# Last image of a non-local block: the split of the probabilities made in pairs of tiles on ScalarE and VectorE

### Which function is being tuned?

```python
g_x     = maxpool2(conv1x1(x, g_w, g_b))          # (16, 1024, 128) after transpose
theta_x = conv1x1(x, theta_w, theta_b)            # (16, 4096, 128) after transpose
phi_x   = maxpool2(conv1x1(x, phi_w, phi_b))      # (16, 128, 1024)
f = einsum('bni,bis->bns', theta_x, phi_x)        # (16, 4096, 1024)
f_div_C = softmax(f, axis=1)                      # over the 4096 pixels
y = einsum('bns,bsi->bni', f_div_C, g_x)          # (16, 4096, 128)
wy = conv1x1(y, W_w, W_b)                         # back to 256 channels
wy = batch norm of wy over images and pixels (batch statistics, eps 1e-5)
return wy + x                                     # x: (16, 256, 64, 64) f32
```

### What was edited?

For the last image the split is made on two tiles at once, 128x1024 elements. The rounded copies of column block 0 are made by VectorE as before, those of the other blocks by ScalarE, and all remainders by VectorE; GpSimd has no more work in this stage. Three pairs are in flight: two in the ring and a third in `phi_hi` and `phi_lo`, which nobody reads after the last score. A pair is rewritten once the products of the third pair before it are done. SyncE's loads wait for VectorE's count alone.

```diff
+        LAST_LO = (B - 1) * (K * NDVE)
+
         def wait_p_lo(eng, v, k, j):
-            if j in POOL_J:
+            if last_image(v):
+                eng.wait_ge(p_lo_dve, LAST_LO + (k * J + 2 * (j // 2) + 2))
+            elif j in POOL_J:
                 wait(eng, p_lo_pool, blk(v, k) * NPOOL + (POOL_J.index(j) + 1))
...
+        def end_pair(k, j):
+            p = (k * J + j) // 2 % 3
+            if p == 2:
+                return tuple(t[:, :].rearrange("p (h n) -> p h n", h=2) for t in (phi_hi, phi_lo))
+            return ring_hi[:, 2 * p:2 * p + 2, :], ring_lo[:, 2 * p:2 * p + 2, :]
+
+        def wait_end_pair_free(eng, k, j):
+            eng.wait_ge(f_mm, tile(B, 0, 0))
+            eng.wait_ge(y_mm, tile(B - 1, k, j) - min(4, k * J + j))
+
+        def probs(v, k, j):
+            if last_image(v):
+                hi, lo = end_pair(k, j)
+                return hi[:, j % 2, :], lo[:, j % 2, :]
+            return ring_hi[:, slot(j), :], ring_lo[:, slot(j), :]
...
@@ SyncE, loads of the output pass
-                sp.wait_ge(p_lo_pool, (blk(B - 1, n) + 1) * NPOOL)
-                sp.wait_ge(p_lo_dve, (blk(B - 1, n) + 1) * NDVE)
+                sp.wait_ge(p_lo_dve, LAST_LO + (n + 1) * J)
...
@@ TensorE, attend
-                split_product(y_bank(v, k), [(gn_hi[:, j, :], gn_lo[:, j, :], ring_hi[:, s, :], ring_lo[:, s, :])],
+                split_product(y_bank(v, k), [(gn_hi[:, j, :], gn_lo[:, j, :], *probs(v, k, j))],
...
@@ ScalarE
+            def end_exp_hi(k, j):
+                wait_end_pair_free(act, k, j)
+                nc.scalar.activation(end_pair(k, j)[0], exp_pair(k, j), ACT.Identity).then_inc(p_hi_made, 2)
...
-                            if k2 < K and (k2 > 0 or (j2 >= 4 and not last_image(v))):
+                            if last_image(v):
+                                if j % 2 == 0 and 0 < k2 < K:
+                                    end_exp_hi(k2, j2)
+                            elif k2 < K and (k2 > 0 or j2 >= 4):
                                 exp_hi(v, k2, j2)
...
@@ VectorE
+            def end_exp_lo(k, j):
+                dve.wait_ge(p_hi_made, tile(B - 1, k, j) + 2)
+                hi, lo = end_pair(k, j)
+                nc.vector.tensor_tensor(lo, exp_pair(k, j), f32(hi), ALU.subtract).then_inc(p_lo_dve, 2)
...
-                            if k2 == k and not (k == 0 and last_image(v)):
+                            if last_image(v):
+                                if j2 % 2 == 0 and 0 < k2 < K:
+                                    end_exp_lo(k2, j2)
+                            elif k2 == k:
                                 exp_lo(v, k2, j2)
...
-                for j in js:
-                    dve.wait_ge(y_mm, tile(B - 1, 0, j) - (3 if part else j))
-                    nc.vector.tensor_copy(ring_hi[:, slot(j), :], exp_tile(0, j)).then_inc(p_hi_made, 1)
-                for j in js:
-                    exp_lo(B - 1, 0, j)
+                for j in js[::2]:
+                    wait_end_pair_free(dve, 0, j)
+                    nc.vector.tensor_copy(end_pair(0, j)[0], exp_pair(0, j)).then_inc(p_hi_made, 2)
+                for j in js[::2]:
+                    end_exp_lo(0, j)
                 softmax_factors(B - 1, part)
...
@@ GpSimd
             main(B - 1, B - 2)
-            main(None, B - 1)
```

More of the change, by code:

```diff
@@ L297, in exp_tile, with exp_pair @@
             return scores[:, j, k * NB:(k + 1) * NB]
+        def exp_pair(k, j):
+            return scores[:, j:j + 2, k * NB:(k + 1) * NB]
         def first_image(b):
@@ L496, in attend @@
                 wait_p_lo(pe, v, k, j)
-                s = slot(j)
-                split_product(y_bank(v, k), [(gn_hi[:, j, :], gn_lo[:, j, :], ring_hi[:, s, :], ring_lo[:, s, :])],
+                split_product(y_bank(v, k), [(gn_hi[:, j, :], gn_lo[:, j, :], *probs(v, k, j))],
                               j == 0, j == J - 1).then_inc(y_mm, 1)
@@ L632, in exp_hi @@
                 if k == 0 and j < 4:
[L634 to L638, removed]
+                    if slot(j) < 2:
+                        wait(act, g_mm, blk(v + 1, K - 1))
                     else:
-                        wait(act, y_mm, tile(v, 0, j) - 3)
+                        wait(act, theta_mm, blk(v + 1, 2))
                 else:
@@ L1034, in main @@
                                 theta_lo(b, k + 1)
-                            if k < K - 1:
+                            if k < K - 1 and not last_image(v):
                                 exp_lo(v, k + 1, 0)
```

### What did one profiled run look like?

The page is one execution under the profiler, slowest core; times in us unless marked ns, Lnnn a source line. Parts: engine busy times, 40 slices in busy tenths (PEclk is TensorE's granted clock), DMA queues, the critical chain, the costliest instruction groups (busy, mean ns, idle before and its releaser), DMA issues. The chain is left out here.

```text
span 2671.1 us, 40555 instructions
## 1 busy us (share of the span) xinstructions
PE 2393.5 (90%) x10378; PEld 1887.9 (71%) x10378; DVE 2121.7 (79%) x4165; ACT 1775.3 (66%) x2833; POOL 1269.7 (48%) x932
## 2 busy tenths in 40 slices
PE   8999999999999999999999999999999988666665
PEld 6777777777777777777777777777777766444443
DVE  7888888888888888888888888888888876665555
ACT  1767676758586767676767767676767687665554
POOL 4455555655555555555555555555655546000000
PEclk9999999999999999999999999999999999988777
DMA  3213131212122121212121213121212117899999
GB/s 113 94 44 99 40 103 40 87 56 71 60 71 71 55 76 59 83 55 81 46 91 51 87 43 99 44 99 40 95 48 79 60 52 235 294 405 406 404 403 368
DMA packets 167444, 321.13 MB, mean 120 GB/s; under 512 B 11744, under 2 KB 12384, under 8 KB 167264
## 3 DMA queue, kind: packets, MB, share of 16 engines
q1 hardware_dynamic: 114272, 218.79, 23.7%
q10 hardware_dynamic: 52992, 100.68, 10.0%
HBM read 218.76 MB, written 100.66 MB: 120 GB/s over the span
## 5 line engine op out<-in xcount | busy, mean ns | idle before, releaser
L1177 POOL TENSOR_TENSOR ring_lo<-scores,ring_hi 128x512 fp32r<-128x512 f32 x512 | 720.8, 1408 | 569.6 <-ACT ring_hi L643 552.5
L643 ACT ACTIVATE ring_hi<-scores 128x512 fp32r<-128x512 f32 x1016 | 612.2, 623 | 285.7 <-PE ty_ps L429 269.3
L909 DVE TENSOR_SCALAR_CACHE_REDUCE scores<-f_ps 128x512 f32<-128x512 f32 x1024 | 682.5, 683 | 117.3 <-POOL ring_lo L1177 88.3
L916 DVE TENSOR_TENSOR ring_lo<-scores,ring_hi 128x512 fp32r<-128x512 f32 x512 | 526.7, 1029 | 101.7 <-ACT ring_hi L643 98.5
L625 ACT ACTIVATE scores<-scores,neg_max 128x2048 f32<-128x2048 f32 x256 | 511.2, 1997 | 12.4 <-ACT y L674 8.7
L427 PE MATMUL f_ps<-th_hi,phi_lo 128*128 128x512 f32 x992 | 404.5, 408 | 69.2 <-DVE th_lo L899 43.6
L427 PE MATMUL ty_ps<-ring_hi,gn_lo 128*128 128x512 f32 x1024 | 420.7, 411 | 26.1 <-DVE gn_lo L960 13.6
L428 PE MATMUL ty_ps<-ring_lo,gn_hi 128*128 128x512 f32 x1024 | 403.2, 394 | 0.0
L429 PE MATMUL ty_ps<-ring_hi,gn_hi 128*128 128x512 f32 x1024 | 402.7, 393 | 0.0
L1165 POOL TENSOR_TENSOR xm_lo<-x_raw,xm_hi 128x512 fp32r<-128x512 f32 x192 | 250.7, 1306 | 296.8 <-ACT xm_hi L653 296.8
L429 PE MATMUL f_ps<-th_hi,phi_hi 128*128 128x512 f32 x992 | 388.9, 392 | 0.0
(11 more groups left out here) (141 smaller groups left out, 4014.8 us busy)
## 6 DMA issues: line engine op xcount, KB each, us to landing
x_raw<-x_dram SPq DMA_DIRECT2D x194, 512.0 KB, 3.5
scores<-x_dram SPq DMA_DIRECT2D x126, 512.0 KB, 15.6
out_dram<-scores ACTq DMA_DIRECT2D x126, 512.0 KB, 8.4
y_dram<-y ACTq DMA_DIRECT2D x128, 256.0 KB, 2.0
scores<-y_dram SPq DMA_DIRECT2D x62, 512.0 KB, 15.9
x_raw<-x_dram SPq DMA_DIRECT2D x64, 256.0 KB, 3.0
out_dram<-x_raw ACTq DMA_DIRECT2D x2, 512.0 KB, 8.2
x_raw<-y_dram SPq DMA_DIRECT2D x1, 512.0 KB, 4.2
```

Source lines behind the costliest of these rows:

```text
L643: nc.scalar.activation(ring_hi[:, slot(j), :], exp_tile(k, j), ACT.Identity).then_inc(p_hi_made, 1)
L909: nc.vector.tensor_scalar(exp_tile(k, j), f_ps[:, j % 4, :], 1.0, None, ALU.mult, ALU.max, accum_out=block_max[:, j, k:k + 1]).then_inc(f_ ...
L916: nc.vector.tensor_tensor(ring_lo[:, slot(j), :], exp_tile(k, j), f32(ring_hi[:, slot(j), :]), ALU.subtract).then_inc(p_lo_dve, 1)
L1177: nc.gpsimd.tensor_tensor(ring_lo[:, slot(j), :], exp_tile(k, j), f32(ring_hi[:, slot(j), :]), ALU.subtract).then_inc(p_lo_pool, 1)
```

### How fast was the old version?

| | |
|---|---|
| time, median of 3 | 2676.08 us (2673.42 to 2677.57) |
| profiled execution, its time | 2672.91 us |
| its span in the trace | 2671.1 us |
| busy share: PE, DVE, ACT, POOL | 90%, 79%, 66%, 48% |
| DMA queues, share of 16 engines | loads 23.7%, stores 10.0% |
| last image's products alone | from 2201.7 us; last copy of y starts at 2274.05 us |
| output pass | first scaling at 2285.03 us, to the end |

### What happened to the run time?

Change in run time: -0.18%.

The changed kernel took 2669.97 us (median of 20 runs, 2665.51 to 2675.26), the kernel before 2675.05 us in its 20 runs: a ratio of 0.9982, 95% interval 0.9975 to 0.9988, or 5.1 us less. The forecast was 2670.5 us.

A forecast was written before the change was run, and what follows sets the result against it. In the last image's products it took waits, mostly for GpSimd's remainders, as the bound, not TensorE. Terms of 1.8, twice 1.1, nothing and four times 0.4 made 5.6 us off, giving 2670.5 us, range 2666 to 2676.

The forecast's parts named there:

- The sum and the time: Last image's products: block 0 1.8, blocks 1 and 2 1.1 each, block 3 nothing, blocks 4 to 7 0.4 each: 5.6 us off.
- Block 0: Last image's first block: the third place lets VectorE round tiles 4 to 7 early; of a 4.4 us wait about 1.8 goes.
- GpSimd's remainders come last: Last image's later blocks: 8.06 us each against TensorE's 6.7, the 1.4 us surplus mostly GpSimd's; blocks 1 and 2 lose 1.1 each.
- VectorE can carry all remainders: Last image's products: all remainders on VectorE take 4 x 1.22 = 4.9 us a block, under TensorE's 6.7.
- The store of y takes some of it back: Last image's later blocks: copies of y wait for the previous block's store, so blocks 4 to 7 lose only 0.4 us each.
- The earlier start carries to the end: Output pass, bound by DMA after a hole between stages: an earlier start carries to the end almost in full.
- The strongest way to the other side: Blocks 3 to 7: earlier loads delay y's stores, 9 us each, end at 2679 us; chance of slower 0.05.

### Why was the prediction right, and where a term was off?

**The main cause.** The change takes 4.7 us out of the last image's products (5.1 us of the kernel's median), by two parts that add up. The third place in phi's space lets VectorE round tiles 4 and 5 of block 0 without waiting for a product, so tile 4's products begin 8.15 us after the first and not 9.80; alone it shortened the stretch up to the first copy of y from 15.86 to 13.33 us (at least 0.66 us of this is TensorE's clock, which rose earlier in that execution) and left the rest as it was. Giving GpSimd's remainders to VectorE shortened the seven later blocks from 56.45 to 53.93 us, alone, and left the first stretch as it was. Both together, without any pair, made 13.18 and 53.80 us, and 0.9982 of the time before; the whole change made 13.67 and 53.95 us, and 0.9982 as well. Each part alone changed the time by less than its interval (0.9996, 0.9987 to 1.0005, and 0.9994, 0.9985 to 1.0003), so the division between the two rests on the traces.

**The sum and the time.** The forecast added up 5.6 us off the stage, and 4.69 us came; from a time before of 2676.08 us this made 2670.5 us, and 2669.97 us was measured. That the time was hit to 0.5 us is in part luck: the median before was 2675.05 us in 20 runs, and the median fell by 5.1 us, 0.4 more than the stage in the two profiles.

**Block 0 (forecast 1.8 us less).** Right in mechanism but for one detail, and 2.19 us in size. The forecast had VectorE round tiles 4 to 7 before the first products are done; only tiles 4 and 5 were, and the rounding of tiles 6 and 7 waited 1.71 us for the products of tiles 0 and 1. It was still early enough. Tile 4's start gave 1.65 us; the rest came after it, as ScalarE had block 1's first two pairs rounded and stood ready when block 0 ended, 0.67 us after the start of its last matmul, where before it was still rounding and copied after 1.20 us. In the changed kernel VectorE has tiles 4 to 7 ready when ScalarE's last exponential ends, and waits 0.33 us for it, so ScalarE now sets this start.

**GpSimd's remainders come last, a surplus of 1.4 us in every block (forecast 1.1 us less in blocks 1 and 2 each).** This is the term that was mis-sized: the two blocks gave 1.24 us and -0.39 us, 0.85 instead of 2.2, and 0.94 us (0.63 and 0.31) with GpSimd's remainders given to VectorE and nothing else changed. The average of 8.06 us hid what else the blocks wait for. The stall of 1.36 us at the end of block 1 was put down to a remainder of GpSimd's, but ScalarE's rounding, late behind a table load of 1.28 us, came before that remainder; with the remainders on VectorE alone a stall of 1.23 us stayed in its place. Block 3's stalls of 0.49 and 0.40 us became one of 0.57, block 4's (0.80 for VectorE and 0.45 for GpSimd) one of 0.41. The rest came from smaller delays of 0.1 to 0.3 us between matmuls at GpSimd's tiles: from one Gram group on TensorE to the next, block 2 took 7.07 us before, with no stall over 0.3 us for a remainder, and 6.60 us with the remainders on VectorE alone. In the changed kernel it took 7.22 us; why pairs lengthen this block, which they do from copy to copy too, no run shows.

**VectorE can carry all remainders.** Right. In the changed kernel 28 pair remainders took 1.22 us each, none beside GpSimd. What had looked like two engines sharing the work was partly one in the other's way: a 128x512 subtraction took VectorE 1142 ns on average beside GpSimd and 685 ns alone. The Trainium skill, page "SBUF — State Buffer", section "SBUF: two separate sides", says of VectorE and GpSimd that their shared ports are an exclusive lock, which a VectorE operation with two SBUF inputs and a GpSimd operation that reads SBUF take in turn, the second being blocked for the whole of the first. The traces agree: a subtraction that VectorE began at 2220.49 us, while GpSimd's ran from 2220.01 to 2221.30 us, took 1.37 us; on average it is 457 ns more, and none once GpSimd has no work. The Trainium skill, page "VectorE: DVE Perf Modes", section "The TRN2 errata", gives (N+151)/0.96 ns for an fp32 `tensor_tensor` add, 691 ns for 512 elements. The subtractions here fit it: 685 ns were measured, and 1221 ns for 1024 elements, where the formula makes 1224 (an estimate from that page).

**The store of y takes some of it back (forecast 0.4 us less in blocks 4 to 7 each).** The sum of 1.6 us was near (measured 0.80, 0.21, 0.13 and 0.32, 1.46 in all), but the reading behind it was too small. I had taken one wait of 0.88 us for all that the store cost before. A second buffer for y took 3.06 us off the later blocks in the kernel before, and 2.99 us in the changed one. So the store is a ceiling of its own, the same 3 us in both, and that small edit alone took as much off the kernel before (0.9981) as the whole change did; it takes back almost nothing of the change, which is worth 2.50 us behind the first copy with it and 2.43 us (53.39 to 50.96) without it. The changed kernel's waits for DMA, 3.4 us, are for the most part not new waits but old ones that now have the right name.

**The earlier start carries to the end.** Right. The output pass, from its first scaling to the end of the span, took 385.1 to 388.9 us in all eight profiles, and 386.1 and 386.8 us before and after. The 4.0 us by which its start came earlier, 2285.03 to 2281.02 us, became 3.3 us of span in this pair of executions and 5.1 us of median over 20 runs each.

**The strongest way to the other side** (earlier loads press the stores back, blocks 3 to 7 at 9 us each) did not come: the stores took 6.1 to 7.3 us to land after the change and 5.7 to 7.4 us before, and the longest of these blocks took 8.3 us. The real danger was another, seen when the third place was taken away again from the changed kernel: with two pairs in flight the stage took 76.3 us, 4.0 more than before the change, and the time was 1.0022 of before (1.0013 to 1.0031). Pairs without the third place make the kernel slower, since each pair's rounding, remainder and products then follow one another.

### What carries over to other kernels?

An average over blocks is not a surplus of each block: lay the blocks side by side at a fixed mark of the limiting engine before a gain is multiplied by their number. For a buffer that a store must leave, add the store's issue time and its time to landing and compare with the next write; the releaser that a wait view names can be another. Before a wait is put down to the engine that ends it, see what that engine waited for. When tiles are grouped into larger instructions in a small ring, count how many groups are in flight: three pairs did as well as singles with four slots, two pairs were worse than what stood before.

### What did the runs show of the hardware?

- A store of 256 KB landed in 2.0 us where the DMA queues were quiet (the first copy's, in all eight profiles) and in 5.0 to 8.1 us while SyncE's loads ran at about 300 GB/s.
- After 2.8 to 4.8 us of idle time between tile 3 and tile 4 of block 0, TensorE's matmuls of 512 columns came 0.43 us apart, its level of 1.2 GHz (the granted clock was 0.50 from 2210.0 to 2216.1 us in the changed kernel), and then 0.23 us apart, 2.4 GHz. The lower level lasted 5.5 us from tile 4's start before, 6.1 in the changed kernel, 3.7 with the third place alone and 3.1 with both parts in single tiles. At 0.2 us a matmul this is worth up to 1.4 us (my estimate, from 7 and 14 matmuls) between kernels that run the same products, so stretches that hold such a start are compared to no better than that. What decides its length, these runs do not show.
- A 128x512 subtraction took VectorE 1142 ns on average while GpSimd ran the same kind of subtraction beside it, and 685 ns without it.
- VectorE's rounding copy of 128x1024 took 0.69 us, a subtraction of the same shape 1.22 us, both without GpSimd beside them.
